# A sparse graph-attention layer on eight cores: norms, gathered products and list building spread over other engines

## The chip, the cores and the metric

The kernel runs on all 8 cores of one Trainium2 chip. Each core computes 512 of the 4096 rows and shares nothing with the others. A core has five engines that each work through one list of instructions in order and wait for each other on semaphores: TensorE (PE), VectorE (DVE), ScalarE (ACT), GpSimd (POOL) and SyncE (SP), which here only issues transfers. The metric is device microseconds (us) of the slowest core.

## The reference

One layer of a graph network. `x` is 4096x256; `adj` is a 4096x4096 integer matrix with a few ones in each row (some two on average).

```
mask = adj + eye
q, k, v = x Wq' + bq, x Wk' + bk, x Wv' + bv       # 8 heads of 32
scores = q k' / sqrt(32), -1e9 where mask == 0
ctx = softmax(scores) v                            # per head
h1 = layernorm(x + ctx Wo' + bo) * g1 + n1
h2 = layernorm(h1 + relu(h1 W1' + b1) W2' + b2) * g2 + n2
```

Since a row has few neighbours, only those are computed: each row's neighbours are found in `adj`, their rows of `x` are gathered, and keys and values are made of the gathered rows.

## The kernel before

A core's 512 rows are four tiles of 128 rows, t = 0 to 3. Each tile goes through these steps, named as in the lists at the top of the code; a number after the name is the tile, a second one a part of it.

- **Find.** The tile's 128 rows of `adj` come in two halves of 1 MB each. `square` (ACT, L531) counts their ones for a check, `find` (DVE, L682) gives the places of the first eight ones in each half, `keys` and `keys2` (DVE, L685 to L713) sort them into 16 slots, write the index of the first two neighbours ("near"), the count of further ones (`cnt`) and a limit per slot (`lim`).
- **The list of further neighbours.** `prefix` (PE, L974) sums the counts over the rows, `pairs` (DVE, L720 to L727) makes a 128x128 band matrix `spread` that tells which row each entry of the list belongs to, `list` (PE, L980) and `index` (DVE, L733 to L739) give its indices ("far").
- **Gather.** `near` and `far` (POOL, L447) fetch the rows of `x`, three gathers a tile.
- **Products.** `turn` (PE, L1002) transposes gathered rows; ACT writes the transpose rounded (`xgT_hi`, L580), DVE the rest of it (`x_lo`, L754). `kv` (PE, L1013) makes keys and values as three rounded products (hi·hi, hi·lo, lo·hi) over two halves of the 256 columns: six matmuls of 512 columns a part, three parts a tile. `qkv` (PE, L967) makes the tile's own q, k and v in plain f32; `vself` (ACT) copies them out, and the next tile's `qkv` waits for that.
- **Scores and softmax.** `q_add`, `q_bk`, `q_self`, `q_lo`, `prod_near`, `prod_far` (POOL), `sum_near`, `sum_far`, `max`, `less` (DVE), `back` and `mxe` (PE), `exp` (ACT), `weigh` (DVE), `weigh_self` and `add_near` (POOL).
- **Context and the first norm.** `ctx` (PE, L1039) adds two products in one bank, one of them with the identity matrix, `ctxn` (DVE) divides, `ctxT` transposes, `wo` (PE, L1056) projects into the same bank; `norm1` (DVE, L836, then mean and variance), `root1` (ACT, L625 and L627) and `norm1b` (DVE, L846) give `nh`. The next tile's `ctx` waits for `nh`, since it writes that bank.
- **Feed-forward and the second norm.** `h1T`, `ff1` and `ff2` (PE, L1063, L1073, L1085) with `relu` (ACT, L620; two parts of tile 3 on DVE); POOL's `residual` (L500, L502) prepares what is added. `norm2`, `root2`, `norm2b` write the output tile, SP stores it. `flags` and `flags2` end in a flag that would start a dense version of the whole layer; with these inputs that never runs.

The order of each engine's steps is written out by hand in four lists (L33 to L65). PE's results go in turn through three PSUM banks (`ring`); a step waits until the bank's last reader is done. SP issues the loads in a fixed order: three small ones (biases, gains, columns), then `adj` 0.0 and 0.1, `wqkv`, `xT`, `adj` of tiles 1 and 2, own `x`, `wo`, `adj` of tile 3, `w1`, `w2`.

Of the kernel before, what the change touches and what calls it, by code (L numbers as in the profile page):

```python
# [27 lines left out]
def steps(text):  # L28
# [5 lines left out]
    bias:0 prefix:0 list:0 qkv:0 spread_T:0 bias:1 bias:2 qkv:1 bias:3 turn:0.1 prefix:1 turn:0.0 qkv:2 list:1 kv:0.2  # L34
    spread_T:1 kv:0.0 qx:0 kv:0.1 turn:1.0 qkv:3 back:0 turn:1.1 kv:1.0 mxe:0 qx:1 kv:1.2 prefix:2 kv:1.1 turn:2.0
    list:2 ctx:0 ctxT:0 qx:2 wo:0 spread_T:2 kv:2.1 turn:2.1 back:1 kv:2.0 h1T:0 kv:2.2 prefix:3 ff1:0.0 mxe:1 ff1:0.2
    ff1:0.1 turn:3.0 ff1:0.3 ff2:0.0 ctx:1 back:2 list:3 ff2:0.1 ctxT:1 ff2:0.2 wo:1 spread_T:3 ff2:0.3 mxe:2 kv:3.0
    turn:3.1 kv:3.1 h1T:1 kv:3.2 ctx:2 qx:3 ff1:1.0 ff1:1.1 ctxT:2 ff1:1.3 back:3 wo:2 ff2:1.0 mxe:3 ff1:1.2 ff2:1.1
# [2 lines left out]
""")
SCALAR_STEPS = steps("""
    square:0 wkv_hi:0 square:1 bias:0 square:2 vself:0 spread_T:0 bias:1 bias:2 square:3 vself:1 turn:0.1 q_hi:0
    bias:3 turn:0.0 square:4 spread_T:1 kv:0.2 kv:0.0 qx:0 q_hi:1 vself:2 kv:0.1 turn:1.0 square:5 vself:3 turn:1.1
    exp:0 qx:1 kv:1.0 kv:1.2 turn:2.0 q_hi:2 kv:1.1 ctxT:0 square:6 qx:2 spread_T:2 root1:0 turn:2.1 kv:2.1 kv:2.0
    h1T:0 kv:2.2 relu:0.0 exp:1 relu:0.2 relu:0.1 relu:0.3 turn:3.0 square:7 ctxT:1 q_hi:3 root1:1 spread_T:3 exp:2
    kv:3.0 turn:3.1 kv:3.1 h1T:1 kv:3.2 qx:3 root2:0 relu:1.0 ctxT:2 relu:1.3 relu:1.1 root1:2 exp:3 relu:1.2 h1T:2
    root2:1 relu:2.3 relu:2.1 ctxT:3 relu:2.0 relu:2.2 root1:3 h1T:3 relu:3.2 root2:2 relu:3.0 root2:3
""")
VECTOR_STEPS = steps("""  # L50
    find:0.0 find:0.1 keys:0 keys2:0 pairs:0 index:0 find:1.0 find:1.1 keys:1 qbias:0 keys2:1 find:2.0 x_lo:0.1
    pairs:1 x_lo:0.0 index:1 find:2.1 qbias:1 keys:2 self:0 find:3.0 x_lo:1.0 sum_far:0 find:3.1 sum_near:0 max:0
    x_lo:1.1 less:0 keys2:2 weigh:0 pairs:2 keys:3 qbias:2 ctxn:0 index:2 x_lo:2.0 sum_far:1 norm1:0 keys2:3 norm1b:0
    x_lo:2.1 sum_near:1 self:1 max:1 less:1 qbias:3 weigh:1 sum_far:2 sum_near:2 pairs:3 self:2 ctxn:1 x_lo:3.0
    index:3 max:2 norm1:1 less:2 self:3 norm1b:1 weigh:2 x_lo:3.1 norm2:0 sum_near:3 ctxn:2 sum_far:3 norm2b:0 max:3
    norm1:2 less:3 norm1b:2 weigh:3 norm2:1 norm2b:1 ctxn:3 norm1:3 norm1b:3 flags:0 norm2:2 norm2b:2 relu:3.1
    relu:3.3 norm2:3 flags2:0 norm2b:3
""")
GPSIMD_STEPS = steps("""
    near:0.0 near:0.1 wkv_lo:1 far:0 qadd:0 q_bk:0 wkv_lo:0 near:1.0 near:1.1 qadd:1 bias_b2:0 q_bk:1 bias_x:0 q_lo:0  # L60
    q_self:0 far:1 prod_far:0 q_self:1 near:2.0 prod_near:0 qadd:2 q_lo:1 near:2.1 q_bk:2 bias_x:1 weigh_self:0 qadd:3
    add_near:0 prod_far:1 q_lo:2 far:2 q_bk:3 near:3.1 prod_near:1 near:3.0 prod_near:2 prod_far:2 weigh_self:1
    q_self:2 add_near:1 q_self:3 far:3 residual:0 bias_x:2 q_lo:3 weigh_self:2 add_near:2 residual:1 bias_x:3
    residual:2 weigh_self:3 add_near:3 residual:3
""")  # L65

def build(nc, x, xT, xT_all, x_own, adj, wqkvT, woT, w1T, w2T, qk_rows, tail_rows, cols, out):  # L70
# [1128 lines left out]
```

## Time and profile before

| what | value |
|---|---|
| time, median of 3 runs | 115.25 us (115.22 to 115.58) |
| time of the profiled execution | 115.36 us |
| its slowest core, first to last instruction (span) | 113.6 us |
| spans of the eight cores | 111.5 to 113.6 us |
| data moved by one core | 14.39 MB |

The profile is of one execution, on the slowest core (core 2). Busy time tells how much an engine did; the chain of waits tells which work ended last, followed back from the end; the table by stretch tells how much of each stage every engine worked. PEclk is the granted clock of PE: 1.00 is 2.4 GHz, 0.50 is 1.2 GHz. Lines L33 to L1192 are those of the kernel.

### The profile page before, as it was taken

What the parts mean: (1) busy time and instruction counts of PE and PEld (TensorE: products, weight loads), DVE (VectorE), ACT (ScalarE), POOL (GpSimd) and SP (SyncE); (2) the same over time, 40 slices, a digit from 0 to 9 for tenths busy, and PEclk for the clock granted to TensorE, in tenths of its full rate; (3) what the DMA queues carried; (4) which work ended last, traced back from release to release, by engine and by line L of the source; (5) the groups of instructions that cost most, each with busy time, mean ns of one, the idle gap of its engine ahead of it and who ended that gap; (6) DMA issues with size and microseconds to landing.
All of it is one profiled execution on the core that took longest, in us unless ns stands there. A gap on an engine that the chain in (4) does not pass through costs nothing.

```text
span 113.6 us, 1607 instructions; the slowest of 8 cores (111.5 to 113.6 us)
## 1 busy us (share of the span) xinstructions
PE 85.7 (75%) x418; PEld 65.7 (58%) x418; DVE 75.6 (67%) x220; ACT 55.1 (48%) x134; POOL 53.9 (47%) x78
## 2 busy tenths in 40 slices
PE   0600004999999993899697999989999999999600
PEld 0300004356668752578365898768899989799400
DVE  2006685994967999966579789797978462564340
ACT  4006075527795793042695578545574255450010
POOL 6400007708867699574279784399901810310000
PEclk9999999999999999557999999999999999999995
DMA  0799999999999998200000100010010010001010
GB/s 7 138 297 295 329 333 332 340 319 309 305 323 295 329 352 314 103 6 0 0 22 28 39 0 3 0 39 0 0 46 0 6 46 0 0 0 49 0 55 6
DMA packets 3712, 14.39 MB, mean 127 GB/s; under 512 B 668, under 2 KB 1714, under 8 KB 2420
## 3 DMA queue, kind: packets, MB, share of 16 engines
q1 hardware_dynamic: 3124, 13.13, 35.2%
q0 software_dynamic: 576, 1.13, 3.9%
q8 instruction: 4, 0.07, 0.2%
q14 instruction: 8, 0.07, 0.2%
HBM read 14.17 MB, written 0.52 MB: 129 GB/s over the span
## 4 chain that ended last, share of the span: by engine, by line
PE 51%; DVE 23%; DMA 12%; issue 7%; SPq 1%; ACT 1%; DVEq 0%; POOLq 0%; ACTq 0%
PE ps L1073 11%; PE ps L967 9%; PE ps L1085 9%; DMA adjb<-in_adj 9%; PE ps L1013 8%; DVE raw L682 6%; PE ps L1039 3%; PE ps L957 3%; DMA work<-in_x,idx 3%; PE ps L1056 3%; PE ps L1002 2%; DVE lim L713 1%; DVE sums L769 1%; DVE xgT_lo L754 1%; PE ps L1063 1%
## 5 line engine op out<-in xcount | busy, mean ns | idle before, releaser
L447 POOL DMA_INDIRECT work<-in_x,idx x12 | 12.5, 1040 | 18.4 <-DVE idx L699 13.1
L531 ACT ACTIVATE work<-adjb 128x2048 uint8<-128x2048 int32 x8 | 15.4, 1924 | 8.7 <-DMA adjb<-in_adj 8.7
L682 DVE FIND_INDEX8 raw<-ones,adjb 128x8 uint32<-128x2056 int32 x8 | 18.3, 2292 | 0.0
L1073 PE MATMUL ps<-h1T,w 128*128 128x128 f32 x128 | 16.1, 278 | 0.0
L1073 PEld LDWEIGHTS ps<-h1T,w 128*128 128x128 f32 x128 | 15.2, 192 | 0.6 <-ACT h1T L609 0.4
L1085 PE MATMUL ps<-w,hid 128*128 128x256 f32 x64 | 15.5, 381 | 0.0
L967 PE MATMUL ps<-wqkv,xTs 128*128 128x512 f32 (+1 forms) x32 | 13.9, 586 | 0.0
L1085 PEld LDWEIGHTS ps<-w,hid 128*128 128x128 f32 x64 | 11.5, 190 | 1.3
L974 PE MATMUL ps<-cnt,work 128*128 128x1 f32 x8 | 1.6, 265 | 12.6 <-DVE cnt L712 12.6
L967 PEld LDWEIGHTS ps<-wqkv,xTs 128*128 128x128 f32 x32 | 6.9, 226 | 5.8 <-issue 5.4
L620 ACT ACTIVATE hid<-ps,col 128x128 f32<-128x128 f32 x28 | 8.4, 365 | 3.3 <-PE ps L1073 3.2
L586 ACT COPY work<-ps 128x512 f32<-128x512 f32 x12 | 7.1, 593 | 5.5 <-PE ps L1013 5.5
L974 PEld LDWEIGHTS ps<-cnt,work 128*128 128x128 f32 x8 | 1.8, 256 | 13.6 <-DVE cnt L712 13.4
L1013 PE MATMUL ps<-wkv_hi,xgT_hi 128*128 128x512 f32 x24 | 9.3, 470 | 0.0
L500 POOL TENSOR_TENSOR res<-nh,g_n 128x256 f32<-128x256 f32 x4 | 3.4, 851 | 12.1 <-DVE nh L846 12.0
L625 ACT ACTIVATE lnv<-mv,eps_c 128x1 f32<-128x1 f32 x8 | 2.4, 294 | 12.9 <-DVE mv L831 12.9
L1013 PE MATMUL ps<-wkv_hi,xgT_lo 128*128 128x512 f32 x24 | 8.4, 434 | 0.0
L1013 PE MATMUL ps<-wkv_lo,xgT_hi 128*128 128x512 f32 x24 | 8.3, 429 | 0.0
L957 PE MATMUL ps<-work,ones_r 1*128 1x256 f32 x16 | 5.3, 469 | 2.7 <-POOL headmask L396 2.7
L580 ACT CAST xgT_hi<-ps 128x256 fp32r<-128x256 f32 (+1 forms) x8 | 3.9, 489 | 5.3 <-PE ps L1002 4.8
L682 DVE MATCH_VALUE_LOAD raw<-ones,adjb 128x8 f32 x8 | 0.7, 85 | 8.5 <-DMA adjb<-in_adj 8.5
L1013 PEld LDWEIGHTS ps<-wkv_lo,xgT_hi 128*128 128x128 f32 x24 | 5.1, 211 | 1.3
(134 smaller groups left out, 178.9 us busy)
## 6 DMA issues: line engine op xcount, KB each, us to landing
...
```

Of the source, the lines that this page charges most:

```text
L447: pool.indirect_dma_start(out=xg[:, t % 2, k, :], out_offset=None, in_=x[:, :], in_offset=bass.IndirectOffsetOnAxis(ap=idx[:, t, k:k + 1], ...
L531: nc.scalar.activation(junk, adjb[:, i * UW:i * UW + HALF], ACT.Square, accum_out=sq[:, i:i + 1]).then_inc(squared, 1)
L580: nc.scalar.copy(xgT_hi[:, i % 2, 0:n, :].rearrange("p k n -> p (k n)"), src[:, 0:n * P]).then_inc(x_hi_ready, 1)
L586: nc.scalar.copy(kvs[:, t % 2, k, :, 0:DK], src.rearrange("p (h d) -> p h d", h=2 * H)).then_inc(read, 1)
L620: ins = nc.scalar.activation(hid[:, v % 2, c, :], src[:, i * P:(i + 1) * P], ACT.Relu, bias=b1_c[:, c:c + 1])
L682: nc.vector.max_index(raw[:, t, b * FOUND:(b + 1) * FOUND], ones8[:, :], adjb[:, i * UW:(i + 1) * UW]).then_inc(found, 1)
L957: ins = nc.tensor.matmul(dst[:, k * D:(k + 1) * D], ones_r[0:1, :], rows[0:1, j * D:(j + 1) * D], start=True, stop=True)
L967: ins = nc.tensor.matmul(dst, xTs[:, k, t * P:(t + 1) * P], wqkv[:, k, c0:c1], start=(k == 0), stop=(k == KD - 1))
L1013: ins = nc.tensor.matmul(dst, a[:, i, first + c, :], w[:, c, :], start=(n == 0), stop=(n == len(parts) - 1))
L1039: ins = nc.tensor.matmul(ctx_bank[:, 0:HE], at, weighed_v[:, t % 2, k, :, :].rearrange("p h d -> p (h d)"), start=(n == 0), stop=(n == 1))
L1073: ins = nc.tensor.matmul(dst[:, i * P:(i + 1) * P], w1[:, k, c * P:(c + 1) * P], h1T[:, v % 2, k, :], start=(k == 0), stop=(k == KD - 1))
L1085: ins = nc.tensor.matmul(ff2_p, hid[:, v % 2, c, :], w2[:, c, :], start=(c == 0), stop=(c == KF - 1))
```

## The change

Seven things change, and with them the order of all four lists.

1. SP no longer issues the three small loads; ACT does, ahead of its table load.
2. All four `bias` products stand at the front of PE's list, and their copies at the front of ACT's.
3. For tiles 0 and 1 (`PLAIN`) `turn` is copied as f32 (ACT), there is no `x_lo`, and `kv` is two plain f32 matmuls in place of six rounded ones.
4. DVE only copies the offset (`pairs`); POOL makes the band matrix in three operations (`spread`). The limits `lim` move to ACT; count and index sum into the operation ahead of them; the own score goes straight to its place.
5. `ctx` is one product; DVE adds the near neighbours' sum ahead of the division.
6. For tiles 0 to 2 (`BY_ACT`) DVE only adds and sums (`norm1`, `norm2`); ACT does mean, squares, root and scaling of both norms (`var1`, `root1`, `var2`, `root2`), and POOL applies gain and bias of the second (`finish`).
7. `ff2` of the tile after waits for DVE's sum instead of the finished output; `flags` moves to an earlier place.

```diff
 TENSOR_STEPS = steps("""
+    bias:0 bias:1 bias:2 bias:3 prefix:0 qkv:0 list:0 qkv:1 spread_T:0 turn:0.0 qkv:2 prefix:1 kv:0.0 turn:0.1 kv:0.1
+    qx:0 list:1 kv:0.2 qkv:3 prefix:2 spread_T:1 turn:1.0 back:0 mxe:0 kv:1.0 kv:1.1 spread_T:2 ctx:0 turn:1.1
+    turn:2.0 list:2 kv:1.2 qx:1 kv:2.0 ctxT:0 kv:2.1 turn:2.1 wo:0 back:1 turn:3.0 qx:2 prefix:3 mxe:1 kv:2.2 kv:3.0
+    list:3 ctx:1 h1T:0 spread_T:3 kv:3.1 ff1:0.1 ff1:0.0 flags:0 ctxT:1 ff1:0.2 back:2 turn:3.1 wo:1 ff2:0.0 mxe:2
+    qx:3 ff2:0.1 kv:3.2 ff2:0.2 h1T:1 ctx:2 ff1:0.3 ff1:1.0 back:3 ff1:1.2 ctxT:2 ff2:0.3 mxe:3 wo:2 ff1:1.1 ff2:1.0
+    ff1:1.3 ff2:1.1 h1T:2 ff2:1.2 ctx:3 ff1:2.0 ff2:1.3 ctxT:3 ff1:2.1 wo:3 ff1:2.3 ff2:2.0 ff1:2.2 ff2:2.1 h1T:3
+    ff2:2.2 ff2:2.3 ff1:3.0 ff1:3.1 ff2:3.0 ff1:3.2 ff2:3.1 ff1:3.3 ff2:3.2 ff2:3.3
 SCALAR_STEPS = steps("""
+    bias:0 bias:1 bias:2 bias:3 wkv_hi:0 square:0 square:1 vself:0 square:2 lim:0 vself:1 square:3 turn:0.0 vself:2
+    q_hi:0 spread_T:0 kv:0.0 turn:0.1 square:4 kv:0.1 qx:0 kv:0.2 square:5 vself:3 turn:1.0 q_hi:1 lim:1 spread_T:1
+    q_hi:2 exp:0 square:6 kv:1.0 kv:1.1 spread_T:2 turn:1.1 turn:2.0 square:7 kv:1.2 qx:1 kv:2.0 ctxT:0 turn:2.1
...
 VECTOR_STEPS = steps("""
+    find:0.0 find:0.1 keys:0 keys2:0 pairs:0 find:1.0 index:0 find:1.1 qbias:0 keys:1 keys2:1 find:2.0 qbias:1 pairs:1
+    find:2.1 self:0 keys:2 keys2:2 index:1 find:3.0 sum_far:0 sum_near:0 max:0 qbias:2 less:0 pairs:2 weigh:0 find:3.1
...
 GPSIMD_STEPS = steps("""
+    near:0.1 near:0.0 spread:0 bias_b2:0 wkv_lo:0 qadd:0 q_bk:0 far:0 wkv_lo:1 q_self:0 qadd:1 q_bk:1 near:1.1
+    near:1.0 spread:1 q_lo:0 qadd:2 q_self:1 q_bk:2 prod_near:0 prod_far:0 far:1 near:2.1 near:2.0 q_lo:1 weigh_self:0
+    spread:2 add_near:0 prod_near:1 near:3.1 far:2 near:3.0 prod_far:1 bias_x:0 q_lo:2 prod_near:2 qadd:3 spread:3
...
+            def spread_(t):
+                pool.wait_ge(off_ready, t + 1)
+                pool.wait_ge(counted, t + 1)
+                nc.gpsimd.tensor_scalar(upto, counting, off[:, t:t + 1], cnt[:, t:t + 1], ALU.subtract, ALU.is_le).then_inc(place_step, 1)
+                nc.gpsimd.tensor_scalar(above[:, :], counting, off[:, t:t + 1], None, ALU.is_gt).then_inc(place_step, 1)
+                pool.wait_ge(place_step, 2 * t + 2)
...
+                nc.gpsimd.tensor_tensor(spread[:, t % 2, :], above[:, :], upto, ALU.mult).then_inc(spread_ready, 1)
...
+            def finish(v):
+                pool.wait_ge(zn_ready, v + 1 - on_vector(v))
...
+                nc.gpsimd.tensor_tensor(o[:, :], res[v % 2][:, :], g2_b, ALU.mult).then_inc(finish_step, 1)
+                pool.wait_ge(finish_step, n)
+                nc.gpsimd.tensor_tensor(o[:, :], o[:, :], n2_b, ALU.add).then_inc(out_ready, 1)
...
+            def variance(i, v, src):
+                st.mark(nc.scalar.activation(nmean[:, i, t:t + 1], total[:, i, t:t + 1], ACT.Copy, scale=-1.0 / D))
+                st.wait()
+                st.mark(nc.scalar.activation(about[:, :], src, ACT.Square, bias=nmean[:, i, t:t + 1], accum_out=square_sum[:, i, t:t + 1]))
...
+            def normal(i, v, src, dst):
...
+                return nc.scalar.activation(dst, src, ACT.Identity, scale=rstd[:, i, t:t + 1], bias=shift[:, i, t:t + 1])
...
             def context(t):
                 dve.wait_ge(ctx_done, t + 1)
+                dve.wait_ge(rows_summed, t + 1)
+                st.mark(nc.vector.tensor_tensor(ctx_p, ctx_p, weighed_v[:, t % 2, 1, :, :], ALU.add))
+                st.wait()
...
             def first_norm(v):
+                if by_act(v):
+                    nc.vector.scalar_tensor_tensor(wo_p, wo_p, 1.0, xr[:, v % T, :], ALU.mult, ALU.add,
+                                                   accum_out=total[:, 0, v % T:v % T + 1]).then_inc(y_ready, 1)
...
             def kv(t, k):
+                if t in PLAIN:
+                    pe.wait_ge(wqkv_in, 16)
+                    parts = [(xgT[:, i, first + c, :], wqkv[:, c, D:3 * D]) for c in range(KD)]
...
             def context(t):
-                for n, (k, at) in enumerate(((1, ident[:, :]), (0, rows_of[:, t % 2, :].bitcast(F32)))):
...
+                pe.wait_ge(weighed, 2 * t + 2)
+                nc.tensor.matmul(ctx_bank[:, 0:HE], rows_of[:, t % 2, :].bitcast(F32),
+                                 weighed_v[:, t % 2, 0, :, :].rearrange("p h d -> p (h d)"), start=True, stop=True).then_inc(ctx_done, 1)
...
                 if u == 0:
+                    if v > 0 and by_act(v - 1):
+                        pe.wait_ge(z_ready, v)
```

## Rows read from the trace of the kernel before

**Rows 1.** The page: its first line, and part 1 (busy us, share, instructions).
```profile
span 113.6 us, 1607 instructions; the slowest of 8 cores (111.5 to 113.6 us)
...
PE 85.7 (75%) x418; PEld 65.7 (58%) x418; DVE 75.6 (67%) x220; ACT 55.1 (48%) x134; POOL 53.9 (47%) x78
```

**Rows 2.** By stretch: length; busy PE, PEld, DVE, ACT, POOL; PEclk; DMA share, GB/s.
```profile
17.40:31.00 13.60, 12.35 (x33) 7.14 (x33) 10.64 (x26) 7.90 (x16) 8.85 (x9) 1.00 0.99 323
31.00:42.60 11.60, 11.60 (x51) 7.85 (x50) 9.55 (x23) 9.19 (x18) 8.71 (x12) 1.00 0.99 324
42.60:45.40 2.80, 0.87 (x6) 0.67 (x6) 2.77 (x4) 0.98 (x4) 2.64 (x4) 1.00 0.82 319
45.40:52.60 7.20, 6.74 (x20) 5.06 (x19) 5.46 (x21) 2.07 (x6) 4.98 (x8) 0.53 0.12 43
52.60:62.30 9.70, 7.79 (x39) 5.48 (x37) 7.54 (x27) 5.89 (x14) 5.44 (x7) 0.99 0.05 15
62.30:106.90 44.60, 44.19 (x273) 38.31 (x273) 30.13 (x90) 22.64 (x72) 19.80 (x26) 1.00 0.04 15
```

**Rows 3.** The chain that ended last, opening (start us, us, engine, tile, line).
```profile
0.81 0.35 SPq L337
...
1.92 0.43 SPq L334
...
17.40 0.60 PE ps L974 x2
...
18.83 0.36 DVE spread L727
...
19.61 5.32 PE ps L967 x8
...
25.15 2.05 PE ps L957 x8
...
27.20 2.78 PE ps L967 x8
```

**Rows 4.** The same chain, its later part, one row for each kind of step.
```profile
48.78 2.56 PE ps L1013 x6
...
62.28 0.44 PE ps L1063 x2
...
76.90 1.40 PE ps L1013 x6
...
79.92 1.09 PE ps L1039 x4
...
85.13 0.86 PE ps L1085 x4
...
106.89 0.44 DVE ps L863
```

**Rows 5.** Groups by line and form (shapes, count | busy us, mean ns | idle before).
```profile
L447 POOL DMA_INDIRECT work<-in_x,idx x12 | 12.5, 1040 | 18.4 <-DVE idx L699 13.1 <-DVE idx L739 3.5 <-issue 1.5
...
L457 POOL TENSOR_TENSOR work<-work,QB 128x528 f32<-128x528 f32 x3 | 4.0, 1317 | 0.5 <-DVE sums L769 0.4
...
L609 ACT ACTIVATE h1T<-ps,col 128x128 f32<-128x128 f32 x8 | 3.2, 455 | 1.6 <-PE ps L1063 1.5
...
L502 POOL TENSOR_TENSOR res<-res,g_n 128x256 f32<-128x256 f32 x4 | 2.9, 732 | 0.3
...
L627 ACT ACTIVATE rstd<-lnv 128x1 f32<-128x1 f32 x8 | 1.6, 203 | 0.3
```

**Rows 6.** VectorE in order of time (start us, us): two limit rows, tile 3's first norm.
```profile
17.26 0.17 DVE L713 TENSOR_SCALAR lim<-listing 128x16 f32<-128x16 f32 x1
...
60.26 1.51 DVE L713 TENSOR_SCALAR lim<-listing 128x16 f32<-128x16 f32 x1
...
95.80 0.43 DVE L836 TENSOR_TENSOR ps<-ps,xr 128x256 f32<-128x256 f32 x1 [2.38 <-PE ps L1056]
...
97.62 0.54 DVE L846 TENSOR_SCALAR nh<-ps,mv,rstd 128x256 f32<-128x256 f32 x1 [0.60 <-ACT rstd L627]
```

More of the change, by code:

```diff
@@ L33 @@
 TENSOR_STEPS = steps("""
[L34 to L38, printed above, removed]
@@ L44 @@
[L44 to L48, printed above, removed]
+    bias:0 bias:1 bias:2 bias:3 wkv_hi:0 square:0 square:1 vself:0 square:2 lim:0 vself:1 square:3 turn:0.0 vself:2
@@ L49 @@
+    relu:2.3 h1T:3 relu:3.0 var2:2 relu:3.2 root2:2 root2:3
 """)
 VECTOR_STEPS = steps("""
[L51 to L54, printed above, removed]
@@ L58 @@
+    keys:3 index:2 x_lo:2.0 ctxn:0 self:1 keys2:3 sum_near:1 sum_far:1 x_lo:2.1 max:1 norm1:0 less:1 x_lo:3.0 pairs:3
+    weigh:1 sum_near:2 index:3 flags:0 ctxn:1 sum_far:2 flags2:0 self:2 qbias:3 max:2 x_lo:3.1 norm1:1 less:2
+    sum_near:3 weigh:2 self:3 sum_far:3 ctxn:2 max:3 norm2:0 less:3 norm1:2 weigh:3 ctxn:3 norm2:1 norm1:3 norm1b:3
+    norm2:2 relu:3.1 relu:3.3 norm2:3 norm2b:3
 """)
 GPSIMD_STEPS = steps("""
-    near:0.0 near:0.1 wkv_lo:1 far:0 qadd:0 q_bk:0 wkv_lo:0 near:1.0 near:1.1 qadd:1 bias_b2:0 q_bk:1 bias_x:0 q_lo:0
@@ L134, in build @@
         cnt = sb("cnt", [P, T])
+        above = sb("above", [P, P])
         listing = sb("listing", [P, T, SLOTS + 2], F32R)
@@ L180, in build @@
         rstd = sb("rstd", [P, 2, T])
+        total, nmean, square_sum, shift = (sb(n, [P, 2, T]) for n in ("total", "nmean", "square_sum", "shift"))
+        about = sb("about", [P, D])
         bad = sb("bad", [P, 3 * T])
@@ L279, in build @@
         finds = [s[1:] for s in VECTOR_STEPS if s[0] == "find"]
-        turns = [s[1:] for s in SCALAR_STEPS if s[0] == "turn"]
+        turns = [s[1:] for s in SCALAR_STEPS if s[0] == "turn" and s[1] not in PLAIN]
         prods = [s for s in GPSIMD_STEPS if s[0] in ("prod_near", "prod_far")]
@@ L284, in last_tile, with by_act, on_vector @@
             return v % T == T - 1
+        def by_act(v):
+            return v % T in BY_ACT
+        def on_vector(v):
+            return sum(not by_act(i) for i in range(v + 1))
         def ring(*s):
@@ L541, in bias, with limit @@
                 nc.scalar.copy((qk_b, bo_b2, g2_n2, g1_n1)[i][:, :], src).then_inc(read, 1)
+            def limit(t):
+                act.wait_ge(counted, t + 1)
+                nc.scalar.activation(lim[:, t, :], listing[:, t, 0:SLOTS].bitcast(F32), ACT.Identity, bias=masked_c[:, 0:1],
+                                     scale=LIFT).then_inc(lim_ready, 1)
             def wkv_hi_(_):
@@ L574, in turn @@
             def turn(t, c):
-                src, _ = ring_out("turn", t, c)
+                src, read = ring_out("turn", t, c)
                 i = 2 * t + c
```

168 lines of the change are left out of this document (101 added, 67 removed).

## The prediction

> **What bounds the kernel now.** I read the page's busy shares first: PE has the largest, 85.7 of a span of 113.6 us [rows 1]. A share over the whole span hides stages, so the table by stretch came second [rows 2]. It has three stages. From 62.3 to 106.9 PE is busy for 44.19 of 44.60 us while DVE has 30.13, ACT 22.64 and POOL 19.80: there PE alone sets the time. From 17.4 to 42.6 PE is nearly as full (12.35 of 13.60 and 11.60 of 11.60), with transfers filling all DMA engines beside it. Between, from 42.6 to 62.3, it loses time in two ways: it stands idle for 1.93, 0.46 and 1.91 us of the three stretches, 4.3 in all, and in one of them the granted clock is 0.53 of full, so of 6.74 busy us some 6.74 x 0.47 = 3.2 are lost at the lower level. The chain of waits came third, for the two ends. Ahead of 17.4 it runs over SP's issues, the first rows of the adjacency matrix and DVE's search to the first product of counts [rows 3]; behind 106.9 it is DVE's last norm and the store [rows 4].
>
> So a change is worth what it takes from PE's list between 17.4 and 106.9, what it takes from PE's idle time there, and how much earlier 17.4 comes. Work taken from DVE is worth nothing by itself.
>
> **The change, part by part, on PE's end at 106.9.**
>
> *Small loads off SP.* The first issue of the adjacency matrix stands at 1.92, behind three others that begin at 0.81 [rows 3]: it comes 1.1 us earlier, and all loads behind it in SP's queue too. ACT issues the three in the same 1.1 us ahead of its first work, the copies of the biases, and nothing on the chain needs those before the count at 16: no cost. Were the transfers, not the issue, the limit at the start, the lead would be 0. I take -1.1. Counting in one operation takes one short DVE instruction off the chain to the count: -0.2.
>
> *Band matrix on POOL, own product ahead of the list.* Now PE ends the count at 18.0 and waits for DVE's band matrix until 19.2; then it does the list and tile 0's own projections, which take 5.32 us there (2.78 for the next tile, at the same granted clock of 1.00) [rows 2, 3]. After the change the projections stand ahead of the list. This fills the wait: -1.2. POOL's band is slower than DVE's: three operations of 128 columns. The two POOL rows of 256 and 528 columns (0.73 and 1.32) give 0.46 for 128 by a straight line [rows 5]; three make 1.4, and with hand-overs 1.5, against 0.8 on DVE (18.4 to 19.2). Two gathers of 1.04 each [rows 5] stand ahead of it on POOL. For tile 0 it is done at some 20, and PE is at the projections until 22: covered. For tiles 1 to 3 the list has a product of keys and values or a gather beside it, so I take nothing; the upper end is three operations at 0.73, 0.9 more than I take, for each of three tiles: 2.7.
>
> *Biases first.* Two biases take 2.05 now, at 25.15, and a third as much again by half [rows 3]: 3.1 us leave the full stretch for the time in which PE waits for the first count. -3.1. At the rate of a first stretch (5.32 against 2.78) all four take some 8 us; begun before 4, they are over by 12, and the count comes at 16.
>
> *Plain f32 products.* A rounded part takes 1.40 at the full clock [rows 4]. A plain one is two matmuls of 512 columns, which the profile counts as four instructions; the own projections have four such and four of half the size in 2.78 [rows 3], so 2/3 of that, 1.85. Six parts: 6 x 0.45 = +2.7 on PE. What it takes away is four subtractions on DVE and the wait of PE for them, which I count below under the middle stage.
>
> *One context product.* Two products of a tile take 1.09 [rows 4]; half of it for four tiles is -2.1. DVE's added sum (0.43 for a like operation [rows 6]) lies between `ctx` and `ctxT`; in the new list PE has other steps between these two in every tile. Without them it would be 0.5 a tile.
>
> *Norms on ACT.* For tile 3, undisturbed, the first norm takes 2.36 from the start of DVE's sum to the end of `nh` (95.80 to 98.16) [rows 6]. On ACT: three one-column operations of 0.20, the logarithm taken as 0.3, the squares and the scaling at 0.6 each (between 0.455 for half the columns with the same two pointers and 0.91, twice that), 0.2 to read the sum [rows 5], 0.3 for six hand-overs: 2.6; with DVE's sum 0.6, 3.2. So each norm is 0.8 later than an undisturbed one. Behind the waiting operation ACT holds `relu` and the copies, for which PE waits. The cover: between `wo` and the step that needs `nh` PE has at least four groups of `ff` products or parts of keys, 4 x 0.86 = 3.4 or more [rows 4], just above 3.2. ACT has 22.64 of 44.60 busy in the last stage [rows 2]; with five chains there, at 2.6 less the 0.5 that ACT had in each, it has some 33 of at most 44.6. So the cover is thin. Bounds: 0, and 0.8 for six norms, 4.8; I take +1.0, nearer to the first, since PE's list has been interleaved wherever it needs a norm. POOL's two operations for an output (2 x 0.73) lie behind PE's work but for tile 3, whose norm stays on DVE; the tail keeps its 6.7.
>
> *The middle stage.* What is lost now is 4.3 idle and 3.2 at the lower clock. PE reaches tile 0's scores earlier, and DVE computes them ahead of its last search rather than behind it. Three waits are new: `qkv:1` directly behind `vself:0` with no biases between, `turn:0.1` on a gather whose index now comes after the projections, `back:0` behind the last `vself`. Bounds 0 and 4.3; I take 3.0, nearer to today's. The lower clock came after a stretch with PE busy for 0.87 of 2.80 us [rows 2]; the new list has no gap as long that I can see, but the gaps are there: bounds 0 and 3.2, I take 1.6. The stage gains 7.5 - 4.6 = 2.9.
>
> **The sum.** 106.9 - 1.1 - 0.2 - 1.2 - 3.1 + 2.7 - 2.1 - 2.9 + 1.0 = 100.0. With the tail of 6.7 the span is 106.7; the profiled execution lies 1.76 above its span (115.36 against 113.6), so 108.5; the median of the runs is 0.1 below that execution: 108.4 us.
>
> **Rivals.**
>
> *POOL takes it back.* POOL gets twelve operations of the band and six for outputs, and before 62.3 it is busy for 30.6 of 44.9 us (the sum of the first five stretches [rows 2]), the gathers' starts not counted. It speaks for this rival that a DVE operation of 0.17 once took 1.51 [rows 6], about the length of a POOL product of 1.32 [rows 5], and against it that this is one case in four of that line. If each band costs 0.9 more and delays the further gathers and the near sums of tiles 1 to 3 (2.7), and one in three of the eighteen new operations holds up a DVE instruction on the path for half a microsecond (3.0), up to 5.7 goes back; at 3.3 of it, the middle, the time is 111.7.
>
> The Trainium skill says of this (SBUF — State Buffer, section "SBUF: two separate sides") that VectorE and GpSimd share a port pair under an exclusive lock, held for a whole instruction. The row of 1.51 agrees with it; by that rule alone the eighteen operations are a loss that no count of busy time shows, and the time would be nearer to 111.7 than to 108.4.
>
> *ACT's queue sets the pace: slower.* The place is each of the six norm chains on ACT. If the copies and `relu` ahead of a chain hold it up, and it then holds up those behind it, PE stands for each. The forecast gain is 6.9; it is gone when each chain costs PE 1.15 more than the cover, and at 1.6 the sum is +9.6, which makes 118.0. For it: seven dependent operations in one in-order queue. Against it: ACT stays under full, and the last stage has PE work without such a need between.
>
> *The transfers do not start earlier.* Then the lead of 1.1 is gone and the rest stays: 109.5.
>
> **How the numbers follow.** The forecast (105.5 to 110.5, the lead lost or not) gets 0.62, POOL's rival (110.5 to 114.9) 0.28, slower by ACT's queue 0.07, and 0.03 that the gains and losses cancel. With 0.3%, 0.35 us, as what a measurement can tell from no change: faster 0.90, same 0.03, slower 0.07. The low end is the sum with the middle stage at 1.7 lost instead of 4.6: 105.5. The high end takes in POOL's rival a little over its middle: 112.5; that leaves out less than 2 in 10.
>
> **What would show it.** Right: the first product of counts at about 16.1; the own projections of tile 0 beginning directly behind it; plain parts of 1.85; the first `h1T` product at 57 to 59 instead of 62.28 [rows 4]; the last `ff2` ending near 100; no stretch at the lower clock, or a short one. Wrong: band operations on POOL well over 0.5 each, PE waiting for `nh` or `relu` in the last stage for more than 2 us in all, or PE's first dense stretch starting no earlier than now.

## The result, and the profile after

The changed kernel takes 111.48 us (median of 4 runs, 110.03 to 111.81), the kernel before beside it 115.41 (115.22 to 115.85): a ratio of 0.961, 95% interval 0.951 to 0.971. Forecast were 108.4 us and a range of 105.5 to 112.5. The same kernel, run twice more among the experiments, took 109.37 and 109.95. The first value lies above the forecast case's own range (105.5 to 110.5) and in that of POOL's rival (110.5 to 114.9), the other two inside the former. In some executions the cores of one die are slower as a whole; the ratios leave these executions out, the medians do not, so a ratio can differ a little from the quotient of the medians.

The page of the changed kernel, profiled at 111.56 us; first line and busy times, against [rows 1]:

```profile
span 109.2 us, 1601 instructions; the slowest of 8 cores (104.1 to 109.2 us)
...
PE 84.9 (78%) x398; PEld 62.6 (57%) x398; DVE 61.2 (56%) x191; ACT 65.4 (60%) x168; POOL 65.3 (60%) x96
```

DVE lost 14.4 us of work, ACT gained 10.3 and POOL 11.4. The table by stretch has the columns of [rows 2]; the stretches run from the first product of counts (17.62) to the first `h1T` (64.24) and on to the last `ff2` (102.63):

```profile
17.62:31.22 13.60, 12.03 (x35) 7.08 (x36) 9.51 (x22) 10.05 (x17) 12.52 (x15) 1.00 0.97 321
31.22:40.47 9.25, 5.65 (x14) 2.55 (x14) 4.58 (x16) 4.28 (x10) 5.80 (x9) 0.82 1.00 313
40.47:54.00 13.53, 12.32 (x44) 6.68 (x44) 11.35 (x31) 11.06 (x23) 11.30 (x14) 1.00 0.37 132
54.00:64.24 10.24, 9.50 (x48) 7.25 (x47) 7.55 (x28) 7.70 (x23) 9.39 (x12) 1.00 0.09 24
64.24:102.63 38.39, 37.86 (x246) 34.07 (x244) 19.02 (x61) 26.71 (x90) 22.95 (x31) 1.00 0.03 10
```

PE is full in the last stage, as before. What it loses ahead of that has moved: the time at the clock of 0.53 from 45 to 53 [rows 2] is gone, and from 31 to 40 there is a new hole with 5.65 busy of 9.25 and a mean clock of 0.82 (a part of the stretch at the lower level, 0.50). The waits of PE name it (us in total, times, longest):

```profile
PE ps L1096 <- DMA work<-in_x,idx: 4.6, 3, 3.6
...
PE ps L1061 <- ACT Vs L600: 1.6, 2, 1.1
PE ps L1128 <- DVE mx L879: 0.8, 1, 0.8
```

PE in order of time (start, length; in brackets idle time and what ended it):

```profile
17.62 0.59 PE L1068 MATMUL ps<-cnt,work 128*128 128x1 f32 x2 [3.60 <-DVE ps L795]
18.07 5.07 PE L1061 MATMUL ps<-wqkv,xTs 128*128 128x512 f32 x8
22.79 0.36 PE L1074 MATMUL ps<-listing,spread 128*128 128x16 f32 x1
24.24 2.82 PE L1061 MATMUL ps<-wqkv,xTs 128*128 128x512 f32 x8 [1.09 <-ACT Vs L600]
...
36.52 0.69 PE L1096 MATMUL ps<-ident,work 128*128 128x128 f32 x2 [3.60 <-DMA work<-in_x,idx]
37.00 3.21 PE L1112 MATMUL ps<-wqkv,hid 128*128 128x512 f32 x4
...
40.32 1.96 PE L1112 MATMUL ps<-wqkv,hid 128*128 128x512 f32 x4
```

The own projections begin right behind the count, as forecast. The list comes behind them at 22.79, so the index of the first further gather comes late, `turn:0.1` (L1096) waits 3.60 for that gather, and the plain part behind it, most of it at the lower clock, takes 3.21 where the next takes 1.96. POOL adds to the lateness (same columns):

```profile
20.21 0.81 POOL L425 TENSOR_SCALAR work<-work,listing,cnt 128x128 f32<-128x128 f32 x1
21.00 0.61 POOL L426 TENSOR_SCALAR above<-work,listing 128x128 f32<-128x128 f32 x1
21.69 0.45 POOL L430 TENSOR_TENSOR spread<-above,work 128x128 fp32r<-128x128 f32 x1
...
24.94 0.69 POOL L443 TENSOR_TENSOR work<-QB,qk_b 128x256 f32<-128x256 f32 x1
25.77 1.10 POOL L471 DMA_INDIRECT work<-in_x,idx  x1
```

A band takes 1.9 us with its gaps, not 1.5, and POOL is busy for 12.52 of the first 13.60 us, against 8.85 before [rows 2]. The index was done at 23.92; the gather started at 25.77, behind two products of queries. The first of these (24.17) needs ACT's copy of the own projections, which ends at 24.11: the chain that ended last goes from the projections over this copy and POOL's products into the gather. So the new order makes the gather late twice, by the list behind the projections on PE and by its place behind these products on POOL. In the kernel before it starts 4.0 us behind the count, here 8.3 (means of the eight cores).

Later the chain that ended last runs over POOL's list, through the last tile's band, into that tile's list and gather:

```profile
58.15 0.68 POOL xr L510
58.83 0.64 POOL QB_lo L456
59.56 1.29 POOL work L481
60.86 0.65 POOL QB L436
61.59 0.81 POOL work L425
62.40 0.60 POOL above L426
63.07 0.47 POOL spread L430
63.58 0.28 PE ps L1074
...
66.71 3.10 DMA work<-in_x,idx
```

In the kernel before, the chain of this part is PE's [rows 4].

### The profile page after: what moved, and what is told of

Same layout as the page of the kernel before. It is cut to its first block, busy times and chain, and to the rows that moved or that the text cites. A ratio compares the mean times of both kernels' runs of the same rounds, so it can differ in the third digit from the quotient of the medians.

```text
span 109.2 us, 1601 instructions; the slowest of 8 cores (104.1 to 109.2 us)
## 1 busy us (share of the span) xinstructions
PE 84.9 (78%) x398; PEld 62.6 (57%) x398; DVE 61.2 (56%) x191; ACT 65.4 (60%) x168; POOL 65.3 (60%) x96
## 4 chain that ended last, share of the span: by engine, by line
PE 51%; DMA 26%; DVE 6%; POOL 5%; ACT 4%; issue 4%; SPq 0%; DVEq 0%; POOLq 0%; ACTq 0%
DMA work<-in_x,idx 15%; PE ps L1182 13%; DMA adjb<-in_adj 11%; PE ps L1168 11%; PE ps L1112 10%; PE ps L1061 7%; PE ps L1151 3%; DVE raw L767 2%; ACT work L571 2%; PE ps L1096 2%; PE ps L1135 2%; POOL QB L436 1%; POOL work L481 1%; PE ps L1158 1%; POOL work L425 1%
## 5 line engine op out<-in xcount | busy, mean ns | idle before, releaser
L1168 PEld LDWEIGHTS ps<-h1T,w 128*128 128x128 f32 x128 | 16.1, 192 | 0.6
L1168 PE MATMUL ps<-h1T,w 128*128 128x128 f32 x128 | 16.3, 275 | 0.0
L1182 PE MATMUL ps<-w,hid 128*128 128x256 f32 x64 | 16.3, 382 | 0.0
L1061 PE MATMUL ps<-wqkv,xTs 128*128 128x512 f32 (+1 forms) x32 | 13.4, 571 | 1.6 <-ACT Vs L600 1.6
L1112 PE MATMUL ps<-wqkv,hid 128*128 128x512 f32 x24 | 12.8, 668 | 0.0
L1051 PE MATMUL ps<-work,ones_r 1*128 1x256 f32 x16 | 7.5, 647 | 6.5 <-DMA work<-in_qk_rows 3.7
L1061 PEld LDWEIGHTS ps<-wqkv,xTs 128*128 128x128 f32 x32 | 6.9, 223 | 7.7 <-issue 7.4
L1051 PEld LDWEIGHTS ps<-work,ones_r 1*128 1x128 f32 x16 | 5.0, 326 | 8.3 <-issue 3.7
L537 POOL TENSOR_TENSOR ob<-res,g_n 128x256 f32<-128x256 f32 x3 | 2.2, 725 | 10.1 <-ACT res L687 10.1
L1096 PE MATMUL ps<-ident,work 128*128 128x128 f32 x24 | 4.3, 296 | 4.6 <-DMA work<-in_x,idx 4.6
L1112 PEld LDWEIGHTS ps<-wqkv,hid 128*128 128x128 f32 x24 | 4.7, 214 | 4.0 <-issue 3.9
L1096 PEld LDWEIGHTS ps<-ident,work 128*128 128x128 f32 x24 | 2.7, 146 | 6.3 <-DMA work<-in_x,idx 6.2
L481 POOL TENSOR_TENSOR work<-work,QB 128x528 f32<-128x528 f32 x3 | 3.9, 1308 | 3.5 <-issue 3.5
L496 POOL TENSOR_TENSOR work<-Vs,e_self 128x264 f32<-128x264 f32 x4 | 2.7, 678 | 2.8 <-ACT e_self L639 2.8
L1151 PE MATMUL ps<-wo,ctxT 128*128 128x256 f32 x16 | 4.3, 391 | 0.0
```

The costliest lines, as they stand in the source:

```text
L1051: ins = nc.tensor.matmul(dst[:, k * D:(k + 1) * D], ones_r[0:1, :], rows[0:1, j * D:(j + 1) * D], start=True, stop=True)
L1061: ins = nc.tensor.matmul(dst, xTs[:, k, t * P:(t + 1) * P], wqkv[:, k, c0:c1], start=(k == 0), stop=(k == KD - 1))
L1096: ins = nc.tensor.transpose(dst[:, i * P:(i + 1) * P], xg[:, t % 2, k, d * P:(d + 1) * P], ident[:, :])
L1112: ins = nc.tensor.matmul(dst, a, w, start=(n == 0), stop=(n == len(parts) - 1))
L1151: ins = nc.tensor.matmul(wo_p, ctxT[:, k, :], wo[:, k, :], start=(k == 0), stop=(k == KD - 1))
L1168: ins = nc.tensor.matmul(dst[:, i * P:(i + 1) * P], w1[:, k, c * P:(c + 1) * P], h1T[:, v % 2, k, :], start=(k == 0), stop=(k == KD - 1))
```

## The experiments

All times are medians; a ratio is to the kernel before, run beside it. "Count" and "end" are the start of the first product of counts and the end of the last `ff2`, each as a mean over the eight cores of the profiled run, worked out from the traces. The runs fall into three groups that ran together: e0 to e3, e4 to e7, e8 to e11. Comparisons with the changed kernel are sharpest within a group (e0 in the first, e8 in the third); the second has no run of it.

| kernel | us | ratio (95%) | count | end |
|---|---|---|---|---|
| before | 115.41 | 1 | 17.3 | 105.6 |
| changed, first time | 111.48 | 0.961 (0.951 to 0.971) | 16.8 | 100.7 |
| e0 changed again | 109.37 | 0.948 (0.943 to 0.952) | 16.5 | 98.8 |
| e8 changed, third time | 109.95 | 0.957 (0.952 to 0.961) | 16.3 | 99.0 |
| e1 small loads back on SP | 110.82 | 0.964 (0.960 to 0.969) | 17.2 | 99.5 |
| e2 own product into the hole | 110.43 | 0.962 (0.958 to 0.967) | 16.8 | 101.0 |
| e3 rounded products back | 109.67 | 0.949 (0.944 to 0.954) | 16.1 | 99.4 |
| e4 squares and scores moved | 114.41 | 0.985 (0.981 to 0.989) | 16.8 | 103.2 |
| e5 as e4, hole filled too | 109.96 | 0.959 (0.954 to 0.963) | 16.8 | 100.4 |
| e6 two context products back | 118.14 | 1.024 (1.018 to 1.031) | 16.3 | 106.3 |
| e7 norms back on DVE | 115.06 | 1.002 (0.998 to 1.006) | 16.6 | 104.8 |
| e9 band back on DVE | 108.01 | 0.939 (0.933 to 0.944) | 16.5 | 97.8 |
| e10 list ahead of own product | 108.87 | 0.942 (0.937 to 0.948) | 16.6 | 98.4 |
| e11 three biases back behind the list | 109.12 | 0.940 (0.934 to 0.946) | 16.4 | 98.5 |

The time is that of the slowest core. In one execution the cores differ in when the count starts (14.9 to 18.0 us in e8), and in whether the granted clock falls to its lower level somewhere between 18 and 66 us. From the same profiled runs, the time from the start of the count to the end of the last `ff2`, for the two kinds of cores apart (number of cores, mean in us):

| kernel | clock 1.00 from 18 to 66 | lower for a time |
|---|---|---|
| before | 1, 86.6 | 7, 88.5 |
| changed, first time | 2, 82.3 | 6, 84.4 |
| e0 changed again | 6, 82.0 | 2, 83.3 |
| e8 changed, third time | 6, 82.0 | 2, 84.8 |
| e1 small loads back on SP | 7, 82.0 | 1, 84.6 |
| e2 own product into the hole | none | 8, 84.2 |
| e3 rounded products back | 2, 82.6 | 6, 83.5 |
| e4 squares and scores moved | 5, 85.1 | 3, 88.6 |
| e5 as e4, hole filled too | 1, 83.9 | 7, 83.5 |
| e6 two context products back | 2, 88.0 | 6, 90.7 |
| e7 norms back on DVE | 4, 86.8 | 4, 89.5 |
| e9 band back on DVE | 5, 81.0 | 3, 81.8 |
| e10 list ahead of own product | 7, 81.5 | 1, 84.0 |
| e11 three biases back behind the list | 5, 82.0 | 3, 82.2 |

The changed kernel gives 82.0 to 82.3 on its cores at the full clock (1.00) each time, so this column shows an edit's effect on the work behind the count, and the other what the lower clock adds. The split is by core and no experiment of its own: a core at the lower clock has mostly waited longer too.

### The changed kernel again, and its start

e0 runs the changed kernel again, e1 gives the three small loads back to SP, ahead of all others.

> The changed kernel itself, beside the edits of this call. Expected 110.5 to 111.8 us, 3 to 4.5% under the kernel before, as in its first four runs (110.03 to 111.81).

```diff
-            act.dma_start(rows[:, 0:2 * D], qk_rows.rearrange("(o d) -> o d", o=1)).then_inc(rows_in, 16)
...
+            sp.dma_start(rows[:, 0:2 * D], qk_rows.rearrange("(o d) -> o d", o=1)).then_inc(rows_in, 16)
...
             for b in range(2):
                 load_rows(0, b)
```

> One part undone: the three small loads are issued by SyncE ahead of the adjacency loads again. Theory A: the earlier issue brings the slowest core nothing, because the second half of tile 0's adjacency rows is searched at 13.16 us in the changed kernel against 12.79 before, although the first half came earlier (8.62 against 9.54); then the time stays within 0.5 us of the changed kernel's. Rival: the lead is there and something behind it eats it; then undoing it costs about 1.1 us, 112.5.

The changed kernel came out faster than expected (109.37). With the loads on SP the time is 1.5 us longer by the medians, 1.9 by the ratios, and the count comes 0.6 us later in the mean of the cores. The lead is real, though the slowest core of the first profile does not show it (17.62 against 17.40): the twelve profiles with these loads on ACT have the count at 16.1 to 16.8, the two with them on SP at 17.2 and 17.3. The first load of the adjacency matrix is issued at 0.80 instead of 1.94, 1.1 earlier as forecast, and the count keeps about half of it. Behind the count nothing differs (82.0 on both kernels' cores at the full clock). Why the time loses more than 0.6 is not shown.

### The hole behind the first further gather

e2 puts tile 3's own product where PE waits, and its copy on ACT with it:

```diff
-    ... kv:0.0 turn:0.1 kv:0.1 qx:0 list:1 kv:0.2 qkv:3 prefix:2
+    ... kv:0.0 qkv:3 turn:0.1 kv:0.1 qx:0 list:1 kv:0.2 prefix:2
```

> One step moved: tile 3's own projections stand ahead of the transpose of tile 0's further rows, for which TensorE waits 2.0 to 3.6 us in every core of the changed kernel; ScalarE's copy of them moves with it. Theory A: that wait is on the path and is what the forecast of the middle stage missed; the projections (2.6 us) fill it: 2 to 3.5 us faster than the changed kernel, 108 to 109.5. Rival: GpSimd's list is the bound in this stage (75 to 93% busy after 31 us), so TensorE waits later for the same chain: under 0.7 us gained.

The wait for the gather shrank, and the time did not fall but rose, 110.43 against 109.37. The waits of PE between the count and the first `h1T`, slowest core of e2:

```profile
PE ps L1122 <- DVE placed L867: 2.3, 1, 2.3
PE ps L1096 <- DMA work<-in_x,idx: 1.8, 3, 1.0
PE ps L1128 <- DVE mx L879: 1.2, 1, 1.2
```

PE now stands 2.3 + 1.2 us for tile 0's scores. With these two waits the lower clock comes on all eight cores: 0.72 to 0.86 from 42 to 54, where every core of the changed kernel has 1.00. Work put into the hole only comes to the next wait earlier, since the gather itself is no earlier.

e4 and e5 tried to bring these scores earlier: ACT's squares of tiles 2 and 3 behind the copies of tile 0, and DVE's scores of tile 0 ahead of the last two searches; e5 has e2's edit as well.

```diff
-    ... index:1 find:3.0 sum_far:0 sum_near:0 max:0 qbias:2 less:0 pairs:2 weigh:0 find:3.1
+    ... index:1 sum_near:0 sum_far:0 max:0 qbias:2 less:0 pairs:2 weigh:0 find:3.0 find:3.1
```

> Order alone, on two engines: ScalarE's counting squares of tiles 2 and 3 stand behind the copies of tile 0's parts instead of between them, and VectorE's scores of tile 0 stand ahead of both searches of tile 3 instead of between them. TensorE's list is unchanged, with its wait for the further rows. Theory B (the first half is paced by a chain through four engines, not by TensorE's list): the scores of tile 0 come some 2 us earlier, and 1 to 2 us of it reach the end, a ratio to the kernel before of 0.93 to 0.94 against 0.948 for the changed kernel. Rival (the wait for the further rows alone sets this stage): 0.945 to 0.952.

> The same order, and tile 3's own projections in TensorE's wait for the further rows. Theory B: in the run that only filled this wait, TensorE then waited 2.3 and 1.2 us for the scores behind a search and two squares, and its clock was granted at 0.72 to 0.86 in the stretch behind; with the scores no longer behind these, the gain of 2 to 3 us stays: a ratio of 0.915 to 0.93. Rival (the clock falls whatever the order, or GpSimd paces the stage): 0.945 or more.

e4 is some 3% slower than the changed kernel, which neither expectation allowed, e5 about equal to it, as the rival said. By the ratios, filling the hole cost 1.7 us in the changed order (e2 against e0) and is worth 3.0 in that of e4. On core 0 of e4, with a clock of 1.00 from 31 to 66, two of PE's waits are:

```profile
PE ps L1112 <- DVE xgT_lo L830: 1.9, 1, 1.9
...
PE ps L1079 <- POOL spread L430: 1.1, 1, 1.1
```

Neither wait is among those of the changed kernel. The remainders for tile 2's products and the band now come late: what was put ahead of DVE's searches was paid for behind them. ACT's squares moved in the same edit, and which of the two moves cost more is not shown.

e10 moves the gather itself: tile 0's band on DVE, its list ahead of the own projections, its index ahead of DVE's next search, its further gather right behind the near ones.

```diff
-    bias:0 bias:1 bias:2 bias:3 prefix:0 qkv:0 list:0 qkv:1
+    bias:0 bias:1 bias:2 bias:3 prefix:0 list:0 qkv:0 qkv:1
...
-    near:0.1 near:0.0 spread:0 bias_b2:0 wkv_lo:0 qadd:0 q_bk:0 far:0 wkv_lo:1
+    near:0.1 near:0.0 far:0 bias_b2:0 wkv_lo:0 qadd:0 q_bk:0 wkv_lo:1
```

> The changed kernel once more, as the measure for the three beside it. The two looks so far gave ratios of 0.961 and 0.948 to the kernel before, and in their profiles six and two of the eight cores showed a granted clock of 0.84 in the stretch from 31 to 42, behind TensorE's wait for the first further gather. If that wait and the clock behind it make the difference, the ratio goes with the number of such cores: near 0.948 with two or fewer, near 0.96 with six. Otherwise the two don't go together.

> Tile 0's band on VectorE, its list ahead of its own projections, its further gather issued directly behind the near ones; all else as changed. My theory: the wait for the first further gather (2 to 3.6 us on TensorE, then the lower clock on some cores) comes from its late issue at 25.5; issued at about 20 it lands by 31, the wait goes, TensorE stands 1.2 us longer for the band as before the change, and the time is 1 to 2.5 us shorter than the changed kernel's. Rival: the chain of tile 0's scores over VectorE and GpSimd sets the stage, as it did when the gap was filled; then the 1.2 us are paid and nothing comes back: 0.5 to 1.5 us longer.

The gather starts 3.8 us behind the count, in the mean of the cores, instead of 8.4. Two rows of PE's waits in e10, slowest core:

```profile
PE ps L1085 <- DVE spread L813: 1.2, 1, 1.2
...
PE ps L1107 <- DMA work<-in_x,idx: 0.2, 1, 0.2
```

The wait of 1.2 for the band is back [rows 3] and that for the gather is gone. The time is 1.1 us shorter than e8 by the medians, 1.7 by the ratios; against e0's ratio of 0.948 the gain is smaller and the intervals overlap. On the cores at the full clock it is 0.4 (81.5 against 82.0). So filling the first wait cost more than it gave; how much of the gain is tile 0's band leaving POOL, e10 does not tell apart.

In this stretch the lower clock goes with the hole. In the three profiles of the changed kernel 10 of 24 cores show 0.84 from 31 to 42, each where PE had waited 2.1 to 3.6 us for the gather (0.7 to 2.7 on the other cores, so between 2.1 and 2.7 the wait alone does not tell); in e10 none does. But the lower clock can come elsewhere: from 42 to 54 the slowest core of e10 shows 0.72, where PE had two waits of 1.2 for scores, and six cores of e3 and three of e9 show 0.86. It costs a core of the changed kernel 1.3 to 2.8 us (the table above, wait included), and one such core can set the time. It is no full account of the spread between the changed kernel's three results: six cores showed it at a ratio of 0.961, but two both at 0.948 and at 0.957. What else makes these differ stays open.

### Part by part

**Biases.** e11 puts three of the four bias products back behind the first list, with their copies.

```diff
-    bias:0 bias:1 bias:2 bias:3 prefix:0 qkv:0 list:0 qkv:1 spread_T:0
+    bias:0 prefix:0 qkv:0 list:0 bias:1 bias:2 qkv:1 bias:3 spread_T:0
```

> Three of the four bias products back to their places behind the first list, their copies with them. Prediction's step: 3.1 us come back into a full stretch, so the time is some 3 us longer than the changed kernel's. Rival: the stretch is not full, TensorE waits there for copies of the projections (1.1) and for the first further gather (2 to 3.6), and the products fill these waits: 0 to 1.2 us longer.

It is not 3 us longer but 0.8 shorter than e8 by the medians, 1.9 by the ratios. The wait for `vself:0` (L1061) is gone in all eight cores, that for the gathers is 0.3 to 2.3 us where e8 has 1.6 to 4.1, and no core shows the lower clock from 31 to 42 (three show it earlier, between 22 and 28). The products fill waits. Not all of it is theirs: the edit also moves `bias_b2` on POOL behind the first further gather, which starts 0.6 us earlier (7.8 behind the count in the mean, 8.4 in e8). On the cores at the full clock the time behind the count is that of e8, 82.0: there the three biases cost nothing, and what the time gains it gains on the slowest cores, which in the profiled run of e8 are the two at the lower clock.

**Plain products.** e3 empties `PLAIN` and puts the four remainders of tiles 0 and 1 back in DVE's list.

```diff
-    PLAIN = (0, 1)
+    PLAIN = ()
```

> One part undone: tiles 0 and 1 use the six rounded matmuls again, with the four subtractions on VectorE. Theory A: TensorE's list is the bound and a plain part costs 0.4 us more there (1.8 against 1.40), so undoing it gains up to 2.4 us where no wait is near; the handover through VectorE gives some of it back: 109.5 to 111. Rival: the wait for the subtraction costs more than the shorter products save: 112 or more.

109.67 against 109.37, the intervals almost the same: as a sum the part is worth nothing either way. The lower clock has moved meanwhile, to six cores with 0.86 from 42 to 54, where e0 has none.

**One context product.** e6 has the two products in one bank again, and PE waits for the near sums; DVE's addition is gone.

```diff
-                pe.wait_ge(weighed, 2 * t + 2)
-                nc.tensor.matmul(ctx_bank[:, 0:HE], rows_of[:, t % 2, :].bitcast(F32), ...
+                for n, (k, at) in enumerate(((1, ident[:, :]), (0, rows_of[:, t % 2, :].bitcast(F32)))):
+                    if k:
+                        pe.wait_ge(rows_summed, t + 1)
...
```

> One part undone: the context is two products in one bank again, and VectorE adds nothing. By the sum of the prediction this costs TensorE 4 x 0.55 = 2.2 us, and all of it lies behind the first scores: 2 us slower than the changed kernel, a ratio of 0.965. Rival: TensorE has that time in waits for the near sums (GpSimd) anyway: under 0.7 us, 0.954 or less.

8.2 us above the changed kernel's 109.95, far more than either expectation, where the second products alone make some 2.1. One row of PE's waits behind 44 us, slowest core; the other seven have the same 4.3:

```profile
PE ps L1137 <- POOL work L505: 4.3, 3, 2.1
```

In the new order `ctx` stands so early that POOL's `add_near` (L505) is not yet done. With one product that wait lies on DVE, and PE goes on. The two together, 6.4, agree with the 6.0 by which the cores at the full clock are longer than e8's; six of the eight cores have the lower clock for a time besides.

**Norms.** e7 gives all first and second norms back to DVE, with the rest of the order kept; `finish` on POOL is gone, and with DVE's norms `ff2` of the next tile waits for the finished output again (part 7 of the change).

```diff
-    BY_ACT = (0, 1, 2)
+    BY_ACT = ()
...
-    ... max:1 norm1:0 less:1 x_lo:3.0 pairs:3
+    ... max:1 norm1:0 less:1 x_lo:3.0 norm1b:0 pairs:3
```

> One part undone: all norms on VectorE again with ScalarE's two operations, GpSimd finishes no output. The prediction said that work taken from VectorE is worth nothing by itself and that the norms on ScalarE cost 1.0: then the time is the same or up to 1 us lower, a ratio of 0.94 to 0.95. Rival: VectorE's share freed in the last stage is what let the interleaved order run without waits: 1.5 us or more slower, 0.96 and up.

115.06, as slow as the kernel before; on the cores at the full clock 4.9 us more behind the count than e8. From the first `h1T` to the last `ff2` it takes 42.0 us in the mean of the cores, against 38.2 in e8, and from the count to the first `h1T` 46.2 against 44.4. The waits of PE in the last stage, slowest core of e7:

```profile
PE ps L1135 <- DVE work L897: 1.4, 1, 1.4
PE ps L1074 <- POOL spread L430: 1.1, 1, 1.1
PE ps L1182 <- DVE ob L968: 0.9, 1, 0.9
```

The last row is the wait for the finished output. DVE in order of time just ahead of the first of these waits shows what delays it:

```profile
73.84 0.54 DVE L935 TENSOR_SCALAR nh<-ps,mv,rstd 128x256 f32<-128x256 f32 x1 [0.81 <-ACT rstd L701]
74.30 0.96 DVE L840 TENSOR_TENSOR work<-work,QB 128x528 f32<-128x528 f32 x1
75.29 0.70 DVE L845 TENSOR_REDUCE sums<-work 128x16 f32<-128x528 f32 x1
...
76.81 0.42 DVE L897 TENSOR_TENSOR work<-work,ps 128x264 f32<-128x264 f32 x1
```

DVE stands 0.81 for ACT's root, and the weighing of the next tile, for which PE's `ctx` waits, is behind it in the same list. DVE is far from full there, busy for 26.4 of the 42.0 us from 63 to 105. It also has some 7.6 us more work in the whole of e7 (69.3 against 61.7 in the mean of the cores); how the loss divides between this work and the places of the norms in the list is not shown. e7 prices the norms within the new order only; in the order before, PE lost nothing to them in the last stage (44.19 busy of 44.60 [rows 2]).

**The band.** e9 makes all four bands on DVE, two operations each; POOL's list loses its four steps, every other order is kept.

```diff
-                nc.vector.tensor_copy(listing[:, t, SLOTS:SLOTS + 2], off_p.to_broadcast([P, 2])).then_inc(off_ready, 1)
+                st.mark(nc.vector.tensor_copy(listing[:, t, SLOTS:SLOTS + 2], off_p.to_broadcast([P, 2])))
...
+                st.mark(nc.vector.tensor_scalar(upto, count, off_p, cnt[:, t:t + 1], ALU.subtract, ALU.is_le))
...
+                nc.vector.scalar_tensor_tensor(spread[:, t % 2, :], count, off[:, t:t + 1], upto, ALU.is_gt,
+                                               ALU.mult).then_inc(spread_ready, 1)
```

> The band matrices of all tiles are made on VectorE again (two operations each), GpSimd has none; all orders stay. Prediction's step (the band on GpSimd costs nothing): within 0.8 us of the changed kernel. Rival that GpSimd takes it back: in the changed kernel GpSimd is busy for 10.3 to 11.4 us of 12 between 42 and 66, each band takes 1.9 there, and the chain of waits runs over it from 58 to 63, so without the bands the time is 1.5 to 3 us shorter. Third: VectorE is the tighter one there (9 to 10 of 12, and its order is now written without these operations), then it is 1 to 2 us longer.

1.9 us shorter than e8, with intervals apart: the lowest median of all kernels run, below both the one before and the changed one, though e10 and e11 lie within its interval. On the cores at the full clock it is 1.0 shorter behind the count (81.0 against 82.0); the rest would be the slowest cores', to which the lower clock here comes later (0.86 from 42 to 54 on three) and costs 0.8. Its stretches, slowest core (columns as above):

```profile
42.00:54.00 12.00, 10.66 (x46) 6.50 (x45) 10.02 (x34) 10.15 (x25) 8.84 (x11) 1.00 0.27 94
54.00:66.00 12.00, 11.47 (x70) 9.47 (x69) 10.42 (x33) 8.89 (x30) 10.19 (x14) 1.00 0.08 21
```

and its chain of waits where the changed kernel's runs over POOL:

```profile
60.97 0.68 PE ps L1146 x2
61.66 0.22 PE ps L1169 x2
61.87 0.11 PE ps L1090
61.98 1.39 PE ps L1123 x6
```

Without the bands POOL leaves this part of the chain; its last further gather starts 45.7 us behind the count in the mean of the cores, in e8 46.9 (45.4 and 46.2 on the cores at the full clock).

The other half of that rival, POOL holding up DVE's instructions, exists, but without the bands too. Twice the same DVE operation in e9, in order of time (start, length), and POOL beside the second:

```profile
41.59 0.28 DVE L878 TENSOR_TENSOR placed<-slot,scr 128x112 fp32r<-128x112 f32 x1
...
64.91 1.26 DVE L878 TENSOR_TENSOR placed<-slot,scr 128x112 fp32r<-128x112 f32 x1
```

```profile
64.65 0.75 POOL L450 TENSOR_TENSOR work<-work,QB 128x264 f32<-128x264 f32 x1
65.34 0.69 POOL L443 TENSOR_TENSOR work<-QB,qk_b 128x256 f32<-128x256 f32 x1
```

The first, with a gather's issue on POOL beside it (41.51) but no product, takes 0.28; the second begins inside two of them, takes 1.26 and is over about when they are. The Trainium skill (SBUF — State Buffer, section "SBUF: two separate sides") says that a VectorE operation with two SBUF inputs and a GpSimd operation lock each other out of a shared port pair; these rows agree. They stand in the kernel without bands on POOL. Over the whole span DVE's busy time was 61.8 in e8 and 64.8 in e9, and the eight operations that it took back are 1.7 + 1.4 of that: the twelve POOL operations had cost DVE next to nothing. What the bands cost is POOL's own time in its list.

The better orders of e9, e10 and e11 were not tried together.

## Why the prediction was right, and where it was wrong

The time came out inside the range, and for the most part not for the reasons given. On the slowest core of the first profile the sum can be checked as three parts. PE's work is its busy time behind the count, less what the lower clock took: before 83.5 - 3.2 = 80.3, after 77.4 - 1.0 = 76.4 (the sums of PE's busy times by stretch, [rows 2] and the table behind the change; 5.65 x 0.18 = 1.0).

| part of PE's end | forecast | measured |
|---|---|---|
| start of the count (loads, counting) | -1.3 | +0.2 |
| PE's work (biases, plain parts, context) | -2.5 | -4.0 |
| idle time and lower clock | -3.1 | -0.5 |
| end of the last `ff2` | -6.9 | -4.3 (106.9 to 102.6) |

By the means over the cores the end moved by -4.9 the first time and by -6.8 and -6.6 in e0 and e8. So the size was met twice of three times, with misses that partly offset each other, which is luck: in the table the work fell by 1.5 more than forecast (not taken apart here), the idle time by 2.6 and the start by 1.5 less. Undone one at a time the parts do not add up either: 8.2 (context), 5.1 (norms) and 1.5 (loads), less 1.9 (band), 1.1 (list) and 0.8 (biases), make 11.0, and the whole change is worth 3.9 to 5.5. The terms one by one:

- **Small loads off SP, -1.1.** Right in kind: the issue is 1.1 earlier, the count 0.6 (e1); undone it costs 1.5 to 1.9 of the time.
- **Own product in the wait for the list, -1.2.** The wait went as said, but the term was wrong in sign: the list, and with it the first further gather, moved behind 5 us of products. Undone together with tile 0's band and the gather's place on POOL (e10), the time falls by 1.1 to 1.7, by 0.4 on the cores at the full clock.
- **Biases first, -3.1.** Wrong. The instructions left the stretch as counted, but PE then waited there for the copy of tile 0 (1.1) and the gather (up to 3.6). The step called the stretch full from the table before and did not ask what would be late once it was shorter. Undone, the time is 0.8 to 1.9 shorter, and equal on the cores at the full clock.
- **Plain products, +2.7.** The duration was right (1.8 a part, forecast 1.85), the price was not: 0 (e3).
- **One context product, -2.1.** Halved as counted (0.45 to 0.55 a tile). Its larger worth in the new order is that PE no longer waits for POOL's near sums: undone, +8.2 (e6).
- **Norms on ACT, +1.0.** Wrong in sign within the new order. The chain's length was right (2.97 us in the rows below, forecast 3.2), and its cover held in the last stage; undone in this order it costs 5.1 (e7). The sentence "work taken from DVE is worth nothing by itself" failed: DVE had idle time to spare, and yet PE waited for what stood in its list behind a norm.

  Tile 0's first norm in the changed kernel, first and last instruction (start, length):

```profile
60.03 0.42 DVE L921 SCALAR_TENSOR_TENSOR ps<-ps,xr 128x256 f32<-128x256 f32 x1
```

```profile
62.43 0.57 ACT L687 ACTIVATE nh<-ps,shift,rstd 128x256 f32<-128x256 f32 x1
```

- **Band on POOL, 0.** Wrong: 1.9 a band instead of 1.5, and 1.9 us of the kernel's time (e9), 1.0 on the cores at the full clock.
- **Middle stage, -2.9.** Wrong on the slowest core: the old loss at the lower clock went, and a new one came 10 us earlier with the gather's wait. Of the three new waits that were named, `turn:0.1` was 3.6 and `qkv:1` 1.1, where 3.0 was taken for the whole stage. The first `h1T` came at 64.24, not at 57 to 59; part of that miss is only that parts of tiles 2 and 3 (`kv:2.2`, `kv:3.0`) now stand ahead of it, which the marker overlooked.
- **The tail.** As forecast: 6.6 from the last `ff2` to the span's end against 6.7.

Of the signs named, the own projections directly behind the count and the plain parts came as said. On the slowest core the count at 17.62 instead of 16.1, the last `ff2` at 102.63 instead of 100, the first `h1T`, the stretch at the lower clock and two band operations above 0.5 (0.81 and 0.61) did not.

Three side sums of the prediction are off without touching its forecast. Three operations at 0.73 are 2.2, 0.7 above the 1.5 taken and not 0.9. The middle of 0 to 5.7 is 2.85, not 3.3. And with POOL's rival spread evenly over its range, some 2.5 in 10 lie above 112.5, not under 2.

Of the rivals, POOL's has its queue confirmed; the bands' hold on DVE, its larger half, is not seen. That the transfers start no earlier is refuted by e1, though only half of the lead reached the count. ACT's queue never set the pace: PE has no wait for `nh` or `relu` in the last stage.
